# A graph network's convolutions gather each tile's edges as 16 contiguous columns, with no column shared by its units

### Which function is being tuned?

```python
h = jnp.maximum(_layernorm(x), 0.0)
# gcn_conv, twice (relu between): edges and self loops, dinv = deg ** -0.5
h = x @ W.T
out = segment_sum(h[src] * (dinv[src] * dinv[dst])[:, None], dst) + b
x = x + out
h = jnp.maximum(_layernorm(x), 0.0)
e = leaky_relu(a1[src] + a2[dst])          # 12 heads
alpha = exp(e - max_dst(e)) / sum_dst(...)
x = x + relu(res + segment_sum(alpha * ft[src], dst))
```

### What was edited?

The edges of all tiles are taken as one contiguous list in columns of 128; a tile's window is 16 columns, its last unit may reach into the first two columns of the next tile's window, and a running lag (a scan over the tiles) says where in its window a tile's edges begin. A unit's edges lie somewhere in 6 or 7 columns, so each unit multiplies all of these (27 columns in a tile for 16 before), with one-hots that are zero for other units' edges. The last tile gathers 10 columns for 9. A convolution has 394 gathers for 417. The shared column, ps_x, its copy and the 16 additions of VectorE go; ScalarE copies the tile's own rows into the sum banks ahead of the tile, in 16 pieces, which also replaces the clearing. The head builds a second index table for the convolutions (2 batches), and of the attention's 3 batches only one is decoded there; the other two are decoded at the start of the first convolution. The second convolution's feature products have a PSUM tile of their own (ps_f), and the last tile's weight product runs as two halves of 64 rows. The attention's first two slots are loaded earlier. If the data were too uneven, a slower layout with 4 aligned columns per unit is taken.

```diff
+CS = US * CPU
+CL = 10
+SPAN = [tuple(range(max(4 * s - 1, 0), 4 * s + 6)) for s in range(US)]
+FREED = [(0, 1, 2), (3, 4, 5, 6), (7, 8, 9, 10), (11, 12, 13, 14, 15)]
+LANDS = [(0, 1), (2, 3, 4, 5), (6, 7, 8, 9), (10, 11, 12, 13), (14, 15)]
+NEEDS = [(0, 1), (2,), (3,), (4,)]
 ...
+                    link(eng.tensor_scalar(t_row[:, :], ps_c[0:1, 160:160 + NT], -float(CS * P), None, ALU.add))
+                    link(eng.tensor_tensor_scan(lag_row[:, 1:NT + 1], t_row[:, :], zero_row[:, :], 0.0, ALU.add, ALU.max))
 ...
+                    some = eng.value_load(cpair[0:1, 0:1], min_val=1, max_val=CN // 2)
+                    eng.wait_ge(k_step, 9)
 ...
+                        eng.tensor_single_scalar(cidx[:, ds(q0, 2 * CB), :], both_c[:, :, :], (1 << SHIFT) - 1, ALU.bitwise_and)
+                        eng.tensor_single_scalar(dst_c[:, :, :], both_c[:, :, :], SHIFT, ALU.arith_shift_right).then_inc(k_dec, 1)
+                        eng.wait_ge(k_dec, i * 4 + 3)
+                        eng.tensor_tensor(near_c[:, :, :], dst_c[:, :, :], tile_c[:, ds(q0, 2 * CB)].unsqueeze(2).to_broadcast([P, 2 * CB, CS]), ALU.subtract).then_inc(k_dec, 1)
+                        eng.wait_ge(k_dec, i * 4 + 4)
+                        eng.scalar_tensor_tensor(out=cdl[:, ds(q0, 2 * CB), :], in0=out_c[:, :, :], scalar=-ALLOF, in1=near_c[:, :, :], op0=ALU.mult, op1=ALU.add).then_inc(k_dec, 1)
 ...
+                    with eng.Fori(0, early) as i:
+                        decode_pair(eng, ps_cols, i)
 ...
-        ring = sb(by_conv, "ring_c", [P, QC, D])
-        hots = [sb(by_conv, f"hots{k}", [P, n, UD]) for k, n in enumerate((2 * CPU, 2 * CPU, US))]
-        slot = [sb(by_conv, f"slot_c{t}", [P, QH + t], I32) for t in range(2)]
-        weights = [weights1, sb(by_conv, "weights1", [P, KB, D])]
+        ring = sb(by_conv, "ring_c", [P, CS, D])
+        hots = [sb(by_conv, f"hots{s}", [P, len(SPAN[s]), UD]) for s in range(US)]
 ...
                         def fetch(q, nu):
-                            def ask(t, k, landed):
-                                eng.indirect_dma_start(out=ring[:, t * QH + k, :], out_offset=None, in_=table,
-                                                       in_offset=bass.IndirectOffsetOnAxis(ap=slot[t][:, k:k + 1], axis=0)).then_inc(landed, 16)
-                            for t in range(2):
-                                eng.wait_ge(slot_ready[t], q + 1)
+                            for s in range(nu):
+                                mine = FREED[s] if nu == US else (FREED[0], tuple(range(FREED[1][0], CL)))[s]
+                                eng.wait_ge(unit_done[s], q + 1)
                                 eng.sem_inc(passed, 1)
-                                for s in range(2 * t, min(2 * t + 2, nu)):
-                                    eng.wait_ge(unit_done[s], q + 1)
-                                    eng.sem_inc(passed, 1)
-                                    for c in range(CPU):
-                                        ask(t, (s - 2 * t) * CPU + c, rows_in[s])
-                            eng.wait_ge(extra_done, q + 1)
-                            eng.sem_inc(passed, 1)
-                            ask(1, QH, extra_in)
-                        last, total = gathered["last"], gathered["total"]
+                                for k in mine:
+                                    if nu < US and k == FREED[2][0]:
+                                        eng.wait_ge(unit_done[2], last + 1)
+                                        eng.sem_inc(passed, 1)
+                                    t, at = k // (CS // 2), k % (CS // 2)
+                                    if at == 0:
+                                        eng.wait_ge(slot_ready[t], q + 1)
+                                        eng.sem_inc(passed, 1)
+                                    eng.indirect_dma_start(out=ring[:, k, :], out_offset=None, in_=table,
+                                                           in_offset=bass.IndirectOffsetOnAxis(ap=slot[t][:, at:at + 1], axis=0)).then_inc(rows_in[land_of(k)], 16)
 ...
+                            for n in range(2):
+                                store_pair(eng, gathered["early_sp"] + n)
 ...
+                                eng.dma_start(slot_g[:, b, :], unit_table[:, b, :]).then_inc(slot_in, 16)
 ...
+                        def lay_own(j, par):
+                            if not isinstance(j, int) or j >= 2:
+                                eng.wait_ge(s_tr, j - 1)
+                            for s in range(units_of(j)):
+                                for g in range(US):
+                                    last = eng.activation(block_of(par, s, g), node(j)[s * UD:(s + 1) * UD, g * GB:(g + 1) * GB], ACT.Copy)
+                            last.then_inc(s_own, 1)
 ...
-                            if has(j, 0):
-                                eng.wait_ge(extra_done, end + 1)
-                                if not isinstance(j, int) or j >= 1:
-                                    eng.wait_ge(s_used, j)
-                                eng.activation(natural[:, :], ps_x[:, 0:D], ACT.Copy).then_inc(s_nat, 1)
 ...
+                            if is_last(jj):
                                 for k in range(KB):
-                                    last = eng.matmul(product(jj)[:, c0:c0 + n], turned(jj)[:, k, :], w[:, k, c0:c0 + n], start=(k == 0), stop=(k == KB - 1))
+                                    for h in range(2):
+                                        last = eng.matmul(ps_sum[NT % 2][h * PH:(h + 1) * PH, 0:D // 2], turned(jj)[:, k, 0:PH], w[:, k, h * D // 2:(h + 1) * D // 2], start=(k == 0), stop=(k == KB - 1), skip_group_check=True)
+                                last.then_inc(s_y, 1)
+                                return
 ...
-                                eng.wait_ge(s_clear, j + 1)
+                                eng.wait_ge(s_own, j + 1)
                                 eng.sem_inc(passed, 1)
 
                                 def visit(q):
                                     for s in range(units_of(j)):
-                                        eng.wait_ge(hot_ready[s // 2], q + 1)
-                                        eng.wait_ge(rows_in[s], q * (16 * CPU) + 16 * CPU)
-                                        for c in range(CPU):
-                                            last = add(par, s, hots[s // 2][:, (s % 2) * CPU + c, :], ring[:, s * CPU + c, :])
+                                        eng.wait_ge(hot_ready[s], q + 1)
+                                        for g in NEEDS[s]:
+                                            eng.wait_ge(rows_in[g], q * (16 * len(LANDS[g])) + 16 * len(LANDS[g]))
+                                        for at, k in enumerate(SPAN[s]):
+                                            if k == CS:
+                                                eng.wait_ge(rows_in[0], q * (16 * len(LANDS[0])) + 32 * len(LANDS[0]))
+                                            for g in range(US):
+                                                last = eng.matmul(block_of(par, s, g), hots[s][:, at, :], ring[:, k % CS, g * GB:(g + 1) * GB], start=False, stop=True, skip_group_check=True)
                                         last.then_inc(unit_done[s], 1)
-                                    eng.wait_ge(hot_ready[2], q + 1)
-                                    eng.wait_ge(extra_in, q * 16 + 16)
-                                    eng.wait_ge(s_nat, j * 2 + 2)
-                                    for c0, n in HALVES:
-                                        last = eng.matmul(ps_x[:, c0:c0 + n], hots[2][:, :, :].rearrange("p s d -> p (s d)"), ring[:, QX, c0:c0 + n], start=False, stop=True, skip_group_check=True)
-                                    last.then_inc(extra_done, 1)
-                                quads_of(eng, j, visit)
-                            if has(j, 1) and is_last(j - 1):
+                                conv_quads(eng, j, visit)
 ...
+                        def next_hot(s, q):
+                            n = sum(k < CS for k in SPAN[s])
+                            first_k = SPAN[s][0]
+                            last = eng.tensor_tensor(hots[s][:, 0:n, :], iota_w[:, (s + 1) * UD:(s + 2) * UD].unsqueeze(1).to_broadcast([P, n, UD]),
+                                                     cdl[:, ds(q, 1), first_k:first_k + n].rearrange("p a c -> p (a c)").unsqueeze(2).to_broadcast([P, n, UD]), ALU.is_equal)
+                            more = len(SPAN[s]) - n
+                            if more:
+                                last = eng.tensor_tensor(hots[s][:, n:n + more, :], iota_w[:, 0:UD].unsqueeze(1).to_broadcast([P, more, UD]),
+                                                         cdl[:, ds(q + 1, 1), 0:more].rearrange("p a c -> p (a c)").unsqueeze(2).to_broadcast([P, more, UD]), ALU.is_equal)
+                            last.then_inc(hot_ready[s], 1)
 ...
```

(201 more changed lines are left out.)

407 lines of the change are left out of this document (254 added, 153 removed).

### What did one profiled run look like?

One profiled execution on the slowest core, in us unless ns is written; L12 is line 12 of the kernel. 1 busy time (PEld: TensorE's weight loads), 2 busy tenths in 40 slices (PEclk: granted clock), 3 DMA queues, 4 the chain that ended last, 5 costly groups with the idle time before them and its releaser, 6 DMA issues. The chain is left out here.

```text
span 2352.2 us, 43432 instructions
## 1 busy us (share of the span) xinstructions
PE 1688.2 (72%) x13383; PEld 970.3 (41%) x13384; DVE 1093.6 (46%) x1947; ACT 760.0 (32%) x2383; POOL 1241.2 (53%) x1297
## 2 busy tenths in 40 slices
PE   6367788787888577877877858882676676667765
PEld 4134444444444334444443434451344444444444
DVE  7423334333334143444443434341666666666667
ACT  6400011100111011111111111121566666666766
POOL 2356566565664455555554545415555555556551
PEclk9968788988888878788878878786777877887878
DMA  7778878777786677777777767637688888888883
GB/s 217 276 258 288 291 259 270 265 268 265 262 270 206 207 255 262 247 261 256 250 259 256 231 231 242 234 105 268 214 267 268 267 272 268 268 265 267 268 267 104
DMA packets 139994, 585.27 MB, mean 249 GB/s; under 512 B 30615, under 2 KB 32751, under 8 KB 139945
## 3 DMA queue, kind: packets, MB, share of 16 engines
q0 software_dynamic: 100272, 497.49, 64.2%
q1 hardware_dynamic: 32563, 67.72, 8.7%
q10 hardware_dynamic: 7110, 19.43, 2.2%
HBM read 534.42 MB, written 50.12 MB: 249 GB/s over the span
## 5 line engine op out<-in xcount | busy, mean ns | idle before, releaser
L708 POOL DMA_INDIRECT ring_c<-table,slot_c x834 | 803.0, 963 | 657.4 <-issue 225.4
L1204 POOL DMA_INDIRECT ring<-table,slot x417 | 412.9, 990 | 296.7 <-issue 101.7
L1455 PE MATMUL ps_acc<-ring,hot_f 128*32 128x195 f32 x3136 | 270.4, 385 | 193.2 <-issue 145.9
L958 DVE TENSOR_TENSOR hots<-iota,units 128x256 f32<-128x256 bf16 x102 | 43.1, 424 | 534.5 <-remote 139.8
L1349 ACT ACTIVATE ring<-ring,weight x1152 | 279.0, 335 | 0.6
L1455 PEld LDWEIGHTS ps_acc<-ring,hot_f 128*32 128x32 f32 x3136 | 142.6, 124 | 317.1 <-issue 232.7
L1621 DVE TENSOR_TENSOR ring<-ring,ps_w 128x3120 f32 x72 | 242.6, 3397 | 15.4 <-issue 10.2
L901 PE MATMUL ps_yb<-weights,sum_tb 128*128 128x512 f32 (+1 forms) x576 | 218.5, 540 | 27.8 <-issue 26.5
L901 PE MATMUL ps_ya<-weights,sum_ta 128*128 128x512 f32 (+1 forms) x576 | 196.0, 497 | 0.0
L906 PE MATMUL ps_sum0a<-ring_c,hots 128*32 128x192 f32 x1600 | 134.1, 360 | 72.7 <-issue 63.0
L906 PE MATMUL ps_sum1a<-ring_c,hots 128*32 128x192 f32 x1536 | 135.1, 363 | 69.0 <-issue 68.8
(11 more groups left out here) (296 smaller groups left out, 2083.7 us busy)
## 6 DMA issues: line engine op xcount, KB each, us to landing
ring_c<-table,slot_c POOLq DMA_INDIRECT x834
table<-weights SPq DMA_DIRECT2D x25, 396.0 KB
table<-nodes SPq DMA_DIRECT2D x25, 384.0 KB
table<-nodes ACTq DMA_DIRECT2D x25, 384.0 KB
turned_table<-weights SPq DMA_DIRECT2D x25, 384.0 KB
nodes<-in_x ACTq DMA_DIRECT2D x24, 384.0 KB
turned_g<-turned_table SPq DMA_DIRECT2D x24, 384.0 KB
out_x<-nodes SPq DMA_DIRECT2D x24, 384.0 KB
```

The lines of the kernel that those rows point to most:

```text
L708: eng.indirect_dma_start(out=ring[:, t * QH + k, :], out_offset=None, in_=table, in_offset=bass.IndirectOffsetOnAxis(ap=slot[t][:, k:k + 1 ...
L958: eng.tensor_tensor(hots[k][:, :, :].rearrange("p (s c) d -> p s c d", c=CPU), iota0[:, :].unsqueeze(1).unsqueeze(2).to_broadcast([P, 2, C ...
L1204: eng.indirect_dma_start(out=ring[:, b * RB + at * FROW:b * RB + (at + 1) * FROW], out_offset=None, in_=table3, in_offset=bass.IndirectOff ...
L1455: last = eng.matmul(acc_of(s, g), hot_f[:, c, s * UD:(s + 1) * UD], ring[:, x0 + g * GW:x0 + (g + 1) * GW], start=False, stop=True, skip_g ...
```

### How fast was the old version?

| what | before |
|---|---|
| timed, median of 3 | 1830.25 us |
| span of the profiled execution | 2352.2 us |
| TensorE (PE) busy | 1688.2 us, 72% |
| VectorE (DVE) busy | 1093.6 us, 46% |
| ScalarE (ACT) busy | 760.0 us, 32% |
| GpSimd (POOL) busy | 1241.2 us, 53% |
| gathers of the convolutions, L708 | 834, 963 ns each |
| gathers of the attention, L1204 | 417, 990 ns each |
| mean traffic of the DMA engines | 249 GB/s |

### What was predicted before the run?

The prediction took gather issue on GpSimd to bound the convolutions. Gains of 29 (first convolution), 10 (second) and 20 (ends), less 10 (head), made about 49 us, so 1783 us, range 1750 to 1835.

### Faster or slower?

Run time went up by 0.63%.

The kernel takes 1840.8 us, the median of 4 runs (1837.56 to 1845.17), against 1829.35 us for the one before (4 runs): the ratio is 1.0063, with a 95% interval of 1.0047 to 1.0078. The change is slower by 11 us, 0.6%, which is small but clear of the interval; 1783 us were forecast, with 1750 to 1835 us as the range.

The account below looks back on a forecast made before the run.

Parts of the forecast that it names:

- The issue of gathers on GpSimd: Both convolutions: one gather takes 0.95 us, the next follows 0.30 us later; 3 x 417 at 1.25 us make 1,564 us.
- The forecast of 29 us: First convolution: 23 gathers fewer at 1.25 us each; TensorE's 18 us a tile stays under the gathers' 20.0 us.
- The head, with its second index chain: Before the first gather: some 15 us of added VectorE steps, with slow decodes exchanged for short ones; about +10 us.
- the shorter ends of the convolutions: End of each convolution: no shared product, copy or additions, half a weight product; about 10 us gained each.
- a sum of TensorE's work: Second convolution: columns 9.9, weights 9.0, features and transposes about 3 us; 22 us a tile, so only about 10 us gained.
- The rivals: Second convolution, from the follow-ups: TensorE's 11 additional column products, or waiting for the next tile's columns, cost the gain.
- The forecast's concern: TensorE, both convolutions: 27 column products take 9.9 us a tile for 5.8 us before, less a shared product of up to 2.9 us.
- The way named for the slower side: TensorE, at lower clock with fewer free columns, sets 25 us a tile (second convolution), 21.5 us (first): 1860 us; slower chance 0.21.
- a cost of profiling: Whole kernel: the profiled span exceeds the timed 1830 us because TensorE often stalls between short matmuls when profiled.
- 22 to 23 us a tile: Second convolution before the change: the estimated time of its traffic and waits, from which only about 10 us would be gained.

### Why was the prediction wrong?

**What was right.** The issue of gathers on GpSimd, 0.95 us and 0.30 us behind it, bounds the first convolution: with 394 gathers in place of 417 it took 502.2 us in place of 524.6 us. The forecast of 29 us from 23 x 1.25 us was 7 us too high; GpSimd waited 13 us for TensorE from 110 to 600 us, and 3 us in the kernel before. The head, with its second index chain, took 8 us more (10 us forecast). The two stretches between stages gave back 4.5 and 7.1 us, where the shorter ends of the convolutions were to give 20 us together. The forecast's terms, 29 + 10 + 20 - 10 = 49 us, give 1781 us, 2 us less than the 1783 us it states.

**The step that failed.** The second convolution was forecast to gain about 10 us, from a sum of TensorE's work: 27 column products, weights, features and transposes, 22 us a tile beside 20 us of gathers. It lost 32.8 us, nearly all of the 34.0 us that the other stretches gained, and with the head's 8 us this made the kernel slower. The sum had no term for ScalarE. A sum of busy times can't show this loss, because the limit was a chain through an engine that was busy 191 of 480 us (700 to 1180 us). The change moved the tile's own rows from VectorE's 16 additions to 16 copies on ScalarE, and put these ahead of the norm and the feature copies that TensorE's transposes wait for. This order is the main cause of the slowdown: with the copies put behind, the kernel took 1792.3 us in place of 1840.8 us.

In the kernel before (its second profile), ScalarE began the norm (L779) at once when the last gathers had landed, the transposes (L888) followed 3.16 us later, and the own rows (L763) were copied behind them:

```profile
1049.64 0.21 ACT L759 ACTIVATE slot_c<-units 128x9 int32 x1 [11.02 <-DMA ring_c<-table,slot_c]
...
1050.00 0.20 ACT L779 ACTIVATE std<-rvar 128x1 f32<-128x1 f32 x1 [0.15 <-issue]
...
1053.16 0.31 PEld L888 LDWEIGHTS ps_yb<-ident,weights 128*128 128x128 f32 x3 [0.32 <-ACT a L804]
...
1054.72 0.81 ACT L763 ACTIVATE ps_xb<-nodes 128x768 f32 x1
```

Timeline of the kernel after in the second convolution; L1022 are the copies of the own rows, L1041 begins the norm, L1064 copies features, L1130 are TensorE's feature products and L1142 its transposes:

```profile
886.60 0.21 ACT L1015 ACTIVATE slot_c<-cidx 128x8 int32 x1 [6.02 <-DMA ring_c<-table,slot_c]
886.84 5.38 ACT L1022 ACTIVATE ps_sum1b<-nodes 32x192 f32 x16
...
889.28 1.62 PE L1130 MATMUL ps_fb<-weights 128*128 128x132 f32 x12
...
892.24 0.20 ACT L1041 ACTIVATE std<-rvar 128x1 f32<-128x1 f32 x1
...
893.83 0.47 ACT L1064 ACTIVATE weights<-ps_fb 128x384 f32<-128x384 f32 x1
...
894.48 1.54 PE L1142 MATMUL ps_fb<-ident,weights 128*128 128x128 f32 x6 [3.58 <-ACT a L1066]
```

The last gathers have landed at 886.60; ScalarE then copies for 5.38 us and only then norms (892.24) and copies features (893.83). TensorE has ended the feature products at 890.90 and is idle 3.58 us ahead of the transposes. Waits of this size, 3.54 to 3.58 us, stand in every second tile from 847 to 1175 us, eight in all; in the tiles between them it is 0.75 us or less. The rest of the chain:

```profile
895.82 10.03 PE L1157 MATMUL ps_yb<-weights,sum_tb 128*128 128x512 f32 x24
...
900.98 0.94 POOL L969 DMA_INDIRECT ring_c<-table,slot_c  x1 [0.30 <-issue]
...
905.78 7.96 PEld L1174 LDWEIGHTS ps_sum1b<-ring_c,hots 128*32 128x32 f32 x200 [0.33 <-issue]
...
908.88 0.94 POOL L969 DMA_INDIRECT ring_c<-table,slot_c  x1 [6.96 <-PE ps_sum1b L1174]
```

The weights' product starts at 895.82 and ends at 905.85, the next tile's products follow, and GpSimd, which had issued its last gather at 900.98, gets a free column only at 908.88, after 6.96 us of idle time.

**The clock makes it worse.** Windows of the kernel after around that wait: us, then busy time (and instructions) of PE, PEld, DVE, ACT and POOL, the granted clock, the DMA engines' share and GB/s.

```profile
888.00:891.00 3.00, 2.90 (x48) 2.32 (x37) 0.46 (x2) 2.90 (x10) 2.09 (x4) 1.00 0.92 320
891.00:895.00 4.00, 0.52 (x3) 0.52 (x4) 0.00 (x0) 3.72 (x13) 3.09 (x4) 0.78 0.87 298
895.00:898.00 3.00, 3.00 (x8) 1.83 (x7) 0.00 (x0) 0.98 (x2) 2.39 (x3) 0.50 0.82 236
898.00:902.00 4.00, 4.00 (x8) 1.63 (x7) 0.00 (x0) 0.21 (x1) 3.00 (x4) 0.74 0.99 396
902.00:906.00 4.00, 4.00 (x23) 2.67 (x25) 0.11 (x1) 0.00 (x0) 0.00 (x0) 1.00 1.02 418
```

The granted clock was 1.00 (2.4 GHz) up to 891 us, TensorE was busy 0.52 of the next 4 us, and then it was granted 0.50 (1.2 GHz) for 3 us with TensorE fully busy. The weights' product of that tile took 10.03 us; in the same kernel the one at 964.12 us, in a tile with only 0.21 us of that wait, took 7.91 us. With ScalarE's order changed the product also took 7.91 us, and the clock over 700 to 1180 us was 1.00, against 0.95. So in that tile a wait of 3.6 us cost some 5.7 us, an estimate from 3.58 + 10.03 - 7.91. The Trainium skill, "TensorE: Matmul & The Clock Gate", Part 1 ("The HAM clock gate"), says that a clock gate passes all of the pulses or half of them, set by how busy TensorE has been recently. This trace agrees, with the 0.50 right behind the idle stretch.

**What shows the cause.** With the 16 copies put behind the norm and the feature copies in the second convolution, and with them the reload of 0.35 us that waits for them, the kernel took 1792.3 us, 48.5 us less than the kernel after and 36 us less than the kernel before; the second convolution's gathers took 518.1 us in place of 564.8 us. That is 13.9 us less than the 532.0 us before, where 10 us had been forecast, and it was reached with all additional products and the ring of 16 columns in place. From the other side, 16 copies into a scratch tile at that place in the kernel before brought it from 1827.3 us to 1873.8 us, and TensorE's wait ahead of the transposes from 2.5 to 78.8 us between 700 and 1180 us. The rivals fell: with 16 in place of 27 column products a tile, and ScalarE's order as in the change, the kernel took 1835.8 us; with the wait for the next tile's first columns left out it took 1842.9 us. The forecast's concern, TensorE's additional products, was real but hidden: once ScalarE's order was mended, leaving them out gave another 19 us (1773.3 us). What holds the second convolution at 507.4 us even then, above 393 x 1.25 = 491 us, was not tested. The way named for the slower side, a TensorE limit of 25 us a tile from a lower clock and fewer free columns, had the right stage and the wrong cause, and the first convolution, for which 21.5 us a tile were named, became 22.4 us shorter.

**The misread profile.** The prediction took the first profile's 522 us above the timed run for a cost of profiling. A second profile of the same kernel spanned 1828.0 us. The weights' product of the second convolution, read as 9.0 us a tile from the first profile, took 192.9/24 = 8.0 us in the second. The gather rhythm read from the first was right all the same; the second convolution before was put at 22 to 23 us a tile, and its 532.0 us of gathers give 532.0/24.5 = 21.7 us (24 full tiles and half of one): the gathers' pace of 17 x 1.25 = 21.3 us and hardly any stall. So there were fewer stalls for the change to win back than assumed.

### What carries over to other kernels?

When work moves from one engine to another, ask not only whether the engine has time for it but what stands behind it in that engine's order: ScalarE, busy 40% of the stretch, cost 48 us because 5.4 us of copies that nobody needed soon stood ahead of some 2 us of work that TensorE waited for (892.24 to 894.42 us in the timeline above). Put what another engine waits for first, and what is only needed a tile later after it. The Trainium skill, "Perfetto Trace Analysis", section "Optimizing Scalar/DVE Operations", warns of engines that are not saturated but cause bubbles on others, and says that breaking up instructions may help; here the pieces were small already (5.38 us for 16, 336 ns each), and order alone removed the bubble.

A short idle stretch of TensorE should be priced with the slower clock behind it. And when a profiled execution is much longer than a timed one, take another before summing from it.

### What did the runs show that was not expected?

Less work for TensorE didn't mean a faster TensorE. With 16 in place of 27 column products a tile, the granted clock of the first convolution (100 to 600 us) was 0.87 where the kernel after had 0.97, and the kernel before had 0.91. The first convolution's gathers took 503.8 us with 16 products and 502.2 us with 27, so there the 11 additional products a tile cost no time that these runs show.

The 16 copies of 32x192 elements into PSUM took 5.38 us on ScalarE, where the kernel before copied the own rows of a tile, 128x768 elements, into PSUM in one instruction of 0.81 us.
